# Three banks for the score tiles of attention, one-bank score buffers, and the scan's carries copied by VectorE

## The chip, the cores and the metric

The kernel runs on one core of a Trainium2 chip. The metric is the time of one execution on the device in microseconds (us). Times of the kernel before: 7412.1, 7414.97 and 7416.42, the median is 7414.97 us. The engines are named as in the profile: PE is TensorE, DVE VectorE, ACT ScalarE, POOL GpSimd, SP the queue that issues most transfers.

## The reference

A tower of three blocks runs over 8 images of 64 channels, 56 x 56. Each image becomes 3136 tokens of 64 channels and one class token, 3137 in all.

```python
def _L0_tok_ref(x, W1, b1, W2, b2, W3, b3):
    t = _unfold3x3(x)
    h1 = relu(einsum('bld,dc->blc', t, W1) + b1)
    s = sigmoid(einsum('blc,cd->bld', h1, W2) + b2)
    return einsum('bld,dc->blc', t * s, W3) + b3

def _mamba(x, ...):                    # 128 inner channels, 16 states, run forward and on flipped channels
    def step(h, inps):
        dt_t, B_t, C_t, u_t = inps
        dA = exp(dt_t[:, :, None] * A)
        h = dA * h + dt_t[:, :, None] * B_t[:, None, :] * u_t[:, :, None]
        y = einsum('bdn,bn->bd', h, C_t)
        return (h, y)

# feed-forward block: attention, then a mixture of 8 experts with 2 chosen
scores = einsum('bhtd,bhsd->bhts', q, k) / sqrt(HD)      # 4 heads of 16, 2 key heads, causal
att = softmax(where(causal, scores, -1e30), axis=-1)
y = einsum('bhts,bhsd->bhtd', att, v)

h = _L0_tok_ref(x, ...)
h = concatenate([cls_tok, h], axis=1)
h = h + _L0_attn_ref(_layernorm(h), ...)    # the two scans
h = h + _L0_ffn_ref(_layernorm(h), ...)     # attention and experts
```

## The kernel before

The program has four stages one behind the other: the tokens, the scan (`mamba_phase`), attention (`attn_phase`) and the experts. In each stage every engine has its own list of instructions, written out by hand with the step numbers at which tasks stand; semaphores count what is done. The change touches the scan and attention.

**The scan.** An image's time axis is cut into Q = 4 pieces of N = 785 columns. With the two directions that makes U = 8 units an image and 64 units in all; partitions are the 128 inner channels. Units with even and odd u are the forward and the backward direction, so unit u continues unit u - 2. A unit runs S = 16 steps, one for each state n. For most n, PE spreads row n of B over the partitions into the PSUM tile `PB`, DVE multiplies it by `du` in place (`input_term`, line 958), ACT writes the decay exp(dt * A) into `dA` (line 867), and DVE scans over the columns with both into `hs` (line 974). For n in `ON_POOL` (2, 6, 10, 14) POOL forms the input term in SBUF (line 1022) and ACT writes the decay into `PB`, so there is no DVE instruction ahead of that scan. POOL multiplies every `hs` by C (line 1028) and PE adds the 16 products up in PSUM. `gate` (line 980) on DVE ends a unit.

The last column of each of the 16 states has to be kept for unit u + 2. Before, ACT does it: `keep_carry`, line 872, copies one column of `hs` into `carry`, four steps behind the scan. For the first six of an image's eight units there is something to keep, which makes 16 x 6 x 8 = 768 copies. A scan waits through `car_r` until the carry of the `hs` buffer that it overwrites has been taken.

**Attention.** An image has 25 blocks of 128 tokens, in NJ = 7 groups j of up to 512 queries. Group j runs NS[j] steps (8, 16, 24, 32, 40, 48, 16, in all 184). The group starts at step 0, 8, 24, 48, 80, 120 and 168. A step e is one key block and one pair of heads. PE makes the transposed scores of both heads (`transposed`, line 1434) in `ST`, ACT takes the exponential into `E` (line 1574), and every second step PE multiplies the values in (`times_v`, line 1454). `ST` is two tiles of two PSUM banks each, so four half banks. Beside this run the tiles for the row maxima, of this image's later groups and of the next image: PE makes a tile of scores of up to 512 columns in one of two banks `MX` (`tile`, line 1411), DVE reduces it (line 1681). An image has 364 tiles, some two a step, spread by `tiles_before`.

The eighth bank, `MI`, is shared by tasks that follow each other in a fixed order: turning the maxima (`MT`, line 1402), the sums of the exponentials (`DEN`), the output projection (`PROJ`, at step 9 of a group), the transposition of the next image (`T`), its query and key projections in seven groups, plain (`Q`) and rotated (`R`), and its values (`V`). Each is a piece of PE work followed by a read of ACT or DVE; the next task waits for that read. The steps at which they stand are `TR0`, `QK0`, `V0`, `MTS`. A group's `Q` stands at step QK0[g], its `R` one step later. PE works through its list in order, so a task that waits for `MI` holds what stands behind it.

## Time and profile before

| | us |
|---|---|
| median of three runs | 7414.97 |
| the profiled execution, its own time | 7395.69 |
| its span | 7393.8 |
| PE busy | 6511.3 (88%) |
| DVE busy | 5640.0 (76%) |
| ACT busy | 4055.6 (55%) |
| POOL busy | 3118.5 (42%) |

The scan takes the span's time from about 540 to 3400 us, attention from about 3580 to 6260 us. A busy time counts the instructions of an engine; waits are outside of it. The busy time of PE counts a matmul until its last column has left, so two that follow closely overlap. The page's 40 slices show PE's granted clock at full speed for most of both stages.

### The profile page before, as it was taken

The numbers are of one execution on the slowest core, as the hardware profiler recorded it, in microseconds if no ns is written. First come the engines' busy times: TensorE is split into PE (matmuls) and PEld (weight loads), VectorE is DVE, ScalarE is ACT, GpSimd is POOL, SyncE is SP. The second block draws the span as 40 slices with busy tenths as digits, with TensorE's granted clock in tenths as the row PEclk, the third lists the DMA queues.
The fourth block names the chain that finished last, engine by engine and source line by source line (L and its number), as shares of the span: only waits on it lengthen the run. The fifth ranks groups of instructions, "written<-read, shape, count | busy, mean of one in ns | idle before, by whom it ended". The sixth has DMA issues, their size and how long they took to land. (4 is left out here: it accounts for less than half of the span.)

```text
span 7393.8 us, 108466 instructions
## 1 busy us (share of the span) xinstructions
PE 6511.3 (88%) x32797; PEld 2866.3 (39%) x32797; DVE 5640.0 (76%) x7505; ACT 4055.6 (55%) x5480; POOL 3118.5 (42%) x2209
## 2 busy tenths in 40 slices
PE   8878888888888888884898989898989998999999
PEld 3334444444444444442233333333333332333333
DVE  3339999999999999994878777777777784667676
ACT  4446666666666666661355545455555555445454
POOL 2118888888888888884101020201111100111111
PEclk9989999999999999996799999999999999999999
DMA  7515655555555556653010100001010100000000
GB/s 112 80 50 196 206 199 195 199 199 196 197 195 198 192 197 198 199 192 70 7 23 12 20 20 18 14 17 22 10 23 9 23 4 15 17 18 19 18 18 15
DMA packets 383757, 667.15 MB, mean 90 GB/s; under 512 B 251874, under 2 KB 261802, under 8 KB 382986
## 3 DMA queue, kind: packets, MB, share of 16 engines
q1 hardware_dynamic: 377162, 647.10, 29.1%
q0 software_dynamic: 3840, 12.85, 1.1%
q8 instruction: 259, 4.24, 0.2%
q14 instruction: 320, 2.62, 0.1%
q10 hardware_dynamic: 2176, 0.34, 0.0%
HBM read 591.41 MB, written 38.85 MB: 85 GB/s over the span
## 5 line engine op out<-in xcount | busy, mean ns | idle before, releaser
L1681 DVE TENSOR_REDUCE at_pm<-at_MX 128x1 f32<-128x512 f32 (+3 forms) x2912 | 1710.1, 625 | 458.3 <-PE at_MX L1411 342.5
L1574 ACT ACTIVATE at_E<-at_ST 128x1024 f32<-128x1024 f32 (+1 forms) x1472 | 1339.7, 923 | 1222.7 <-PE at_ST L1434 828.6
L1028 POOL TENSOR_TENSOR mb_hc<-mb_hs,mb_cs 128x785 f32<-128x785 f32 x1024 | 1746.0, 1714 | 393.2 <-DVE mb_hs L974 346.7
L735 PE MATMUL mb_PY<-mb_hc,mb_ident 128*128 128x512 f32 (+1 forms) x4096 | 1529.8, 510 | 0.0
L1411 PE MATMUL at_MX<-at_KS,at_QS 96*128 96x512 bf16 (+3 forms) x2912 | 1083.9, 376 | 195.1 <-DVE at_pm L1681 139.9
L974 DVE TENSOR_TENSOR_SCAN mb_hs<-mb_dA,mb_carry,mb_PB 128x785 f32<-128x785 f32 x576 | 1065.5, 1850 | 133.2 <-DVE mb_PB L958 97.1
L735 PEld LDWEIGHTS mb_PY<-mb_hc,mb_ident 128*128 128x128 f32 x4096 | 761.8, 197 | 630.6 <-issue 523.2
L1434 PE MATMUL at_ST<-at_QS,at_KS 98*128 98x512 bf16 (+3 forms) x3488 | 947.1, 332 | 39.7 <-DMA at_QS<-at_m 38.8
L958 DVE TENSOR_TENSOR mb_PB<-mb_du,mb_PB 128x785 f32<-128x785 f32 x768 | 738.2, 961 | 72.9 <-PE mb_PB L722 61.6
L1454 PE MATMUL at_PO<-at_E,at_V 128*32 128x512 f32 (+3 forms) x6976 | 723.2, 502 | 16.7 <-ACT at_O L1581 14.6
L1411 PEld LDWEIGHTS at_MX<-at_KS,at_QS 96*128 96x128 bf16 x2912 | 286.2, 99 | 1163.1 <-DVE at_pm L1681 979.4
L867 ACT ACTIVATE mb_dA<-mb_dt,mb_a_neg 128x785 f32<-128x785 f32 x768 | 714.3, 939 | 7.6 <-issue 4.8
L722 PE MATMUL mb_PB<-mb_bc,mb_sel 96*128 96x512 bf16 (+1 forms) x1536 | 393.2, 338 | 313.2 <-DVE mb_hs L974 307.8
L1813 POOL TENSOR_TENSOR at_Y<-at_O,at_rec 128x512 f32<-128x512 f32 (+1 forms) x56 | 64.3, 1149 | 1314.6 <-DVE at_rec L1695 1314.6
L2273 DVE TENSOR_TENSOR mo_hh<-mo_S,mo_H 128x1024 f32<-128x1024 f32 x300 | 365.8, 1220 | 251.9 <-PE mo_H L2053 169.5
L867 ACT ACTIVATE mb_PB<-mb_dt,mb_a_neg 128x785 f32<-128x785 f32 x256 | 234.0, 914 | 552.5 <-DVE mb_hs L974 552.5
L2144 ACT ACTIVATE mo_S<-mo_H 128x1024 f32<-128x1024 f32 x300 | 306.8, 1023 | 386.9 <-PE mo_H L2040 382.9
L1022 POOL TENSOR_TENSOR mb_dBs<-mb_du,mb_bs 128x785 f32<-128x785 f32 x256 | 473.7, 1850 | 0.1
L1434 PEld LDWEIGHTS at_ST<-at_QS,at_KS 98*128 98x128 bf16 x3488 | 318.6, 100 | 226.8 <-issue 73.0
L974 DVE TENSOR_TENSOR_SCAN mb_hs<-mb_dA,mb_PB 128x785 f32<-128x785 f32 x192 | 343.8, 1791 | 40.1 <-DVE mb_PB L958 27.3
L974 DVE TENSOR_TENSOR_SCAN mb_hs<-mb_PB,mb_carry,mb_dBs 128x785 f32<-128x785 f32 x192 | 351.7, 1832 | 7.1 <-ACT mb_carry L872 6.2
L2040 PE MATMUL mo_H<-mo_f,mo_wf 64*128 64x512 f32 x1200 | 341.5, 643 | 0.0
(252 smaller groups left out, 8328.9 us busy)
## 6 DMA issues: line engine op xcount, KB each, us to landing
mb_cs<-scratch_bc_rows SPq DMA_DIRECT2D x512, 785.0 KB, 4.4
mb_bs<-scratch_bc_rows SPq DMA_DIRECT2D x256, 392.5 KB, 4.4
tok_img<-in_x_dram SPq DMA_DIRECT2D x16, 784.0 KB, 14.1
at_QS<-at_parts SPq DMA_DIRECT2D x192, 52.0 KB, 2.2
at_QS<-at_parts SPq DMA_DIRECT2D x192, 48.0 KB, 2.1
at_X<-scratch_h SPq DMA_DIRECT2D x8, 800.0 KB, 5.6
mo_x<-scratch_x SPq DMA_DIRECT2D x50, 128.0 KB, 2.4
mo_h<-scratch_h SPq DMA_DIRECT2D x50, 128.0 KB, 2.5
```

What stands on the lines that cost most here:

```text
L722: mm = pe.matmul(PB[n % 2][:, lo:hi], sel[:, n, :], bc[u % 2][:, lo:hi], start=True, stop=True)
L735: mm = pe.matmul(PY[:, lo:hi], ident[:], hc[n % KB][:, lo:hi], start=False, stop=n == S - 1, skip_group_check=True)
L867: act.activation(dst, dt[k][:], ACT.Exp, scale=a_neg[k][:, n:n + 1]).then_inc(dA_r, 1)
L958: dve.tensor_tensor(PB[n % 2][:, 0:N], du[u % 2][:], PB[n % 2][:, 0:N], ALU.mult).then_inc(dB_r, 1)
L974: dve.tensor_tensor_scan(hs[n % KB][:], *terms, 0.0 if u < 2 else carry[k][:, n:n + 1], ALU.mult, ALU.add).then_inc(h_r, 1)
L1022: pool.tensor_tensor(dBs[at % 2][:], du[u % 2][:], bs[at % 2][:], ALU.mult).then_inc(dBs_r, 1)
L1028: pool.tensor_tensor(hc[n % KB][:], hs[n % KB][:], cs[:, n % KB, :], ALU.mult).then_inc(hc_r, 1)
L1411: mm = pe.matmul(MX[k][:, 0:w], QS[par][0:96, h, i * P:i * P + P], KS[par][0:96, h // 2, 512 * c:512 * c + w], start=True, stop=not diag)
L1434: mm = pe.matmul(dst, KS[par][:, kv, k * P:k * P + P], QS[par][:, h, a:a + w], start=True, stop=not diag)
L1454: mm = pe.matmul(PO[32 * h:32 * h + 32, oa:oz], V[par][:, k, kv, :], src[:, hh, a:z], start=k == 0, stop=k == min(4 * j + 3, NB - 1), skip ...
L1574: act.activation(E[(SOFF[j] + e) % 4][:, :, a:z], ST[(SOFF[j] + e) % 2][:, :, a:z], ACT.Exp, scale=SC).then_inc(e_r, 1)
L1681: dve.tensor_reduce(pm[:, i % 4, h, c:c + 1], MX[(TOFF[j] + n) % 2][:, 0:w], AX.X, ALU.max).then_inc(mx_r, 1)
```

## The change

**Carries.** ACT no longer has `keep_carry`. DVE has it, as a `tensor_copy` of the last column of `hs`, 128 x 1 float32 from SBUF to SBUF. It stands behind the next state's input term and ahead of the scan of that state. Where the state before was one of `ON_POOL`, two copies stand in the same place. The scan's wait for `car_r` now concerns the carry of unit u - 2 that it starts from.

**Rings of three.** `ST` becomes three tiles of one bank and `MX` three tiles of one bank. PE's score matmuls for one head now signal by themselves, ACT takes one exponential for each head, 512 columns at most, and PE waits for a bank before each head. `ring` gives the bank and `back` how far the last use of it lies back.

**Tasks of MI.** `R` stands two steps behind `Q`. The table `QK0`, `MTS`, `TR0` and `V0` move, and with them the reads and splits behind each.

```diff
         def carries(b, u, n):
-
-            if u >= Q * 2 - 2:
-                return (b * (U - 2) + (U - 2)) * S
-            return b * (U - 2) * S + (u * S + n + 1)
+            return b * (U - 2) * S + u * S + n + 1
...
-                def keep_carry(w, u, n):
-                    act.wait_ge(h_r, w * S + n + 1 + H_0)
-                    act.activation(carry[u % 2][:, n:n + 1], hs[n % KB][:, N - 1:N], ACT.Copy).then_inc(car_r, 1)
-
                 def unit(b, u, first, last):
                     w, q = b * U + u, u // 2
                     for n in range(S):
                         decay(w, u, n)
-                        if n >= 4 and u < U - 2:
-                            keep_carry(w, u, n - 4)
-                        if n < 4 and 0 < u < U - 1:
-                            keep_carry(w - 1, u - 1, S - 4 + n)
...
-                    if u > 0:
-                        dve.wait_ge(car_r, (carries(b, u, n - KB) if n >= KB else carries(b, u - 1, n + S - KB)) + CAR_0)
+                    if u > 1:
+                        dve.wait_ge(car_r, carries(b, u - 2, n) + CAR_0)
...
+                def keep_carry(w, u, n):
+                    if u < U - 2:
+                        dve.wait_ge(h_r, w * S + n + 1 + H_0)
+                        dve.tensor_copy(carry[u % 2][:, n:n + 1], hs[n % KB][:, N - 1:N]).then_inc(car_r, 1)
...
                         if n not in ON_POOL:
                             input_term(w, u, n)
+                            if n == 0 and u > 0:
+                                keep_carry(w - 1, u - 1, S - 1)
+                            if n > 1 and n - 1 in ON_POOL:
+                                keep_carry(w, u, n - 2)
+                            if n > 0:
+                                keep_carry(w, u, n - 1)
...
+    RING = 3
+
+    def ring(par, i, n):
+        return (par * n + i) % RING
+
+    def back(par, i, n):
+        wrapped = 2 * n % RING
+        return RING if par or i >= wrapped else wrapped
-    MTS = [n - 6 for n in NS]
+    MTS = [n - 8 for n in NS]
...
-    LN0, TR0, V0 = 2, 34, 92
+    LN0, TR0, V0 = 2, 32, 91
...
-    QK0 = [42, 49, 57, 63, 74, 80, 89]
+    QK0 = [44, 48, 59, 63, 67, 76, 80]
...
-                        if s == QK0[g] + 1:
+                        if s == QK0[g] + 2:
                             out.append((f"R{g}", 1))
...
-        ST = [ctx.enter_context(nc.psum_tensor(f"at_ST{k}", [P, 2, 512], F32)) for k in range(2)]
-        MX = [ctx.enter_context(nc.psum_tensor(f"at_MX{k}", [P, 512], F32)) for k in range(2)]
+        ST = [ctx.enter_context(nc.psum_tensor(f"at_ST{k}", [P, 512], F32)) for k in range(RING)]
+        MX = [ctx.enter_context(nc.psum_tensor(f"at_MX{k}", [P, 512], F32)) for k in range(RING)]
...
-                    pe.wait_ge(mx_r, m + 1)
+                    k, d = ring(par, TOFF[j] + n, NTI), back(par, TOFF[j] + n, NTI)
+                    pe.wait_ge(mx_r, m - d + 1 + 3)
...
-                    if hh == 0:
-                        pe.wait_ge(e_r, g + 1)
-                    k2 = (SOFF[j] + e) % 2
+                    i = 2 * (SOFF[j] + e) + hh
+                    k, d = ring(par, i, 2 * NSI), back(par, i, 2 * NSI)
+                    pe.wait_ge(e_r, 2 * g + hh - d + 1 + 4)
...
-                    if hh == 1:
-                        mm.then_inc(st_w, 1)
+                    mm.then_inc(st_w, 1)
...
-                    act.activation(E[(SOFF[j] + e) % 4][:, :, a:z], ST[(SOFF[j] + e) % 2][:, :, a:z], ACT.Exp,
-                                   scale=SC).then_inc(e_r, 1)
+                    for hh in range(2):
+                        act.wait_ge(st_w, 2 * g + hh + 1)
+                        act.activation(E[(SOFF[j] + e) % 4][:, hh, a:z], ST[ring(par, 2 * (SOFF[j] + e) + hh, 2 * NSI)][:, a:z], ACT.Exp,
+                                       scale=SC).then_inc(e_r, 1)
```

DVE in the scan stage, states 2 to 4 of a unit, before. The rows with `mb_hs` are the scans (the list prints them as SCALAR_TENSOR_TENSOR), those that write `mb_PB` the input terms, `mb_yz` the gate.

```order
L974 SCALAR_TENSOR_TENSOR mb_hs<-mb_PB,mb_carry,mb_dBs 128x785
L958 TENSOR_TENSOR mb_PB<-mb_du,mb_PB 128x785
L974 SCALAR_TENSOR_TENSOR mb_hs<-mb_dA,mb_carry,mb_PB 128x785
L958 TENSOR_TENSOR mb_PB<-mb_du,mb_PB 128x785
L980 TENSOR_TENSOR mb_yz<-mb_sz,mb_PY 128x785
L974 SCALAR_TENSOR_TENSOR mb_hs<-mb_dA,mb_carry,mb_PB 128x785
```

The same place of the changed kernel, where the lines are 963 for the scan, 947 for the input term, 974 for the gate and 969 for the copy:

```order
L963 SCALAR_TENSOR_TENSOR mb_hs<-mb_PB,mb_carry,mb_dBs 128x785
L947 TENSOR_TENSOR mb_PB<-mb_du,mb_PB 128x785
L969 COPY mb_carry<-mb_hs 128x1 x2
L963 SCALAR_TENSOR_TENSOR mb_hs<-mb_dA,mb_carry,mb_PB 128x785
L947 TENSOR_TENSOR mb_PB<-mb_du,mb_PB 128x785
L969 COPY mb_carry<-mb_hs 128x1
L974 TENSOR_TENSOR mb_yz<-mb_sz,mb_PY 128x785
L963 SCALAR_TENSOR_TENSOR mb_hs<-mb_dA,mb_carry,mb_PB 128x785
```

The copies of states 1 and 2 stand together ahead of the scan of state 3, and that of state 3 ahead of the gate and the scan of state 4.

PE in attention, the scores of one step (`at_ST`) and tiles for the maxima (`at_MX`), before; what a row waits for stands in brackets.

```order
L1411 MATMUL at_MX<-at_KS,at_QS 128x512 [waits at_mx_r]
L1424 REGISTER_ALU
L1434 MATMUL at_ST<-at_QS,at_KS 128x512 [waits at_e_r]
L1434 MATMUL at_ST<-at_QS,at_KS 128x512
L1408 REGISTER_ALU
```

And in the changed kernel, where these are lines 1419 and 1443:

```order
L1419 MATMUL at_MX<-at_KS,at_QS 128x512 [waits at_mx_r]
L1433 ISA
L1443 MATMUL at_ST<-at_QS,at_KS 128x512 [waits at_e_r]
L1433 REGISTER_ALU
L1443 MATMUL at_ST<-at_QS,at_KS 128x512 [waits at_e_r]
L1417 REGISTER_ALU
```

Each head's scores have a wait of their own now.

DVE in attention, the first projection group of the next image: `at_t` from `at_cos` reads `Q` out of `MI`, `at_t` from `at_sin` reads `R`, `at_m` is the second read of `MT`. Before:

```order
L1662 TENSOR_TENSOR at_t<-at_MI,at_cos 96x512
L1680 REGISTER_ALU
L1681 TENSOR_REDUCE at_pm<-at_MX 128x1
L1680 REGISTER_ALU
L1681 TENSOR_REDUCE at_pm<-at_MX 128x1
L1688 REGISTER_ALU
L1689 TENSOR_TENSOR at_m<-at_MI,at_m 4x512
L1660 REGISTER_ALU
L1662 TENSOR_TENSOR at_t<-at_MI,at_sin 96x512
```

In the changed kernel:

```order
L1671 TENSOR_TENSOR at_t<-at_MI,at_cos 96x512
L1689 REGISTER_ALU
L1690 TENSOR_REDUCE at_pm<-at_MX 128x1
L1689 REGISTER_ALU
L1690 TENSOR_REDUCE at_pm<-at_MX 128x1
L1689 REGISTER_ALU
L1690 TENSOR_REDUCE at_pm<-at_MX 128x1
L1689 REGISTER_ALU
L1690 TENSOR_REDUCE at_pm<-at_MX 128x1
L1669 REGISTER_ALU
L1671 TENSOR_TENSOR at_t<-at_MI,at_sin 96x512
```

Four reductions stand between the two reads of the projections in place of two, and the read of the maxima is no longer among them.

## Rows read from the trace of the kernel before

**Rows 1.** Windows by stage: start:end length, busy time of engines, clock, DMA.
```profile
540.00:3400.00 2860.00, 2466.58 (x8756) 1315.68 (x8756) 2589.35 (x1863) 1824.57 (x2716) 2424.84 (x1412) 0.94 0.59 195
3540.00:6600.00 3060.00, 2744.69 (x17748) 1044.53 (x17746) 2258.39 (x4008) 1601.58 (x1882) 413.34 (x397) 0.96 0.08 16
```

**Rows 2.** Windows inside attention, same columns.
```profile
3600.00:6200.00 2600.00, 2334.04 (x15495) 892.39 (x15497) 1989.78 (x3443) 1390.42 (x1627) 345.19 (x262) 0.97 0.08 16
6000.00:6100.00 100.00, 92.69 (x557) 31.27 (x555) 84.60 (x145) 54.53 (x62) 3.79 (x3) 1.00 0.02 5
```

**Rows 3.** Waits in attention, PE's and DVE's: total us, times, longest.
```profile
PE at_MX L1411 <- DVE at_pm L1681: 126.1, 229, 2.5
...
DVE at_pm L1681 <- PE at_MX L1411: 330.0, 574, 6.2
DVE at_pm L1681 <- PE at_MX L1414: 88.4, 134, 1.1
```

**Rows 4.** Timeline in attention: start, length, instruction [idle before <-releaser].
```profile
5102.51 1.06 PE L1454 MATMUL at_PO<-at_E,at_V 128*32 128x512 f32 x8
...
5103.51 0.39 PE L1411 MATMUL at_MX<-at_KS,at_QS 96*128 96x512 bf16 x1
...
5103.93 0.69 DVE L1681 TENSOR_REDUCE at_pm<-at_MX 128x1 f32<-128x512 f32 x1 [0.47 <-PE at_MX L1411]
...
5105.26 1.10 PE L1387 MATMUL at_MI<-at_T,at_w_qk 128*96 128x512 f32 x2 [1.37 <-DVE at_m L1689]
...
5106.96 0.60 ACT L1574 ACTIVATE at_E<-at_ST 128x512 f32<-128x512 f32 x1 [3.29 <-PE at_ST L1437]
```

**Rows 5.** Groups by form on ACT: count, busy us, mean ns.
```profile
L1574 ACT ACTIVATE at_E<-at_ST 128x1024 f32<-128x1024 f32 x1072 | 1078.3, 1023 | 858.4 <-PE at_ST L1434 747.1 <-PE at_ST L1437 109.7
...
L872 ACT ACTIVATE mb_carry<-mb_hs 128x1 f32<-128x1 f32 x768 | 143.7, 187 | 0.0
```

**Rows 6.** Groups by form on DVE: a short reduction.
```profile
L1684 DVE TENSOR_REDUCE at_negm<-at_pm 128x4 f32<-128x4 f32 x32 | 5.1, 158 | 1.1
```

**Rows 7.** Waits of DVE in the scan stage.
```profile
DVE mb_hs L974 <- DVE mb_PB L958: 124.4, 469, 0.3
...
DVE mb_hs L974 <- ACT mb_carry L872: 31.4, 112, 0.4
```

**Rows 8.** Timeline of DVE in the scan stage.
```profile
2004.63 0.96 DVE L958 TENSOR_TENSOR mb_PB<-mb_du,mb_PB 128x785 f32<-128x785 f32 x1
2005.87 1.79 DVE L974 TENSOR_TENSOR_SCAN mb_hs<-mb_dA,mb_PB 128x785 f32<-128x785 f32 x1 [0.28 <-DVE mb_PB L958]
2007.58 0.96 DVE L958 TENSOR_TENSOR mb_PB<-mb_du,mb_PB 128x785 f32<-128x785 f32 x1
2008.44 0.96 DVE L980 TENSOR_TENSOR mb_yz<-mb_sz,mb_PY 128x785 f32<-128x785 f32 x1
...
2011.02 0.96 DVE L958 TENSOR_TENSOR mb_PB<-mb_du,mb_PB 128x785 f32<-128x785 f32 x1
2012.26 1.79 DVE L974 TENSOR_TENSOR_SCAN mb_hs<-mb_dA,mb_PB 128x785 f32<-128x785 f32 x1 [0.28 <-ACT mb_carry L872]
```

**Rows 9.** Timeline of POOL, the same stretch.
```profile
2001.18 5.19 POOL L1028 TENSOR_TENSOR mb_hc<-mb_hs,mb_cs 128x785 f32<-128x785 f32 x3
...
2011.27 1.85 POOL L1028 TENSOR_TENSOR mb_hc<-mb_hs,mb_cs 128x785 f32<-128x785 f32 x1 [1.29 <-DVE mb_hs L974]
```

**Rows 10.** Timeline of the last stage: POOL, and DVE with two SBUF inputs.
```profile
6811.05 1.04 POOL L2335 TENSOR_TENSOR mo_fd<-mo_x,mo_rstd 128x512 f32<-128x512 f32 x1
...
6811.34 0.80 DVE L2245 TENSOR_TENSOR mo_m<-mo_eq,mo_top 128x32 f32<-128x32 f32 x1
```

**Rows 11.** Line 2245, one instruction per token group: durations.
```profile
L2245 DVE TENSOR_TENSOR mo_m<-mo_eq,mo_top x50: 191/694/914, 6291.0 to 7355.7; 128x32 f32<-128x32 f32 x50
```

**Rows 12.** Timeline of the first stage: a four-column copy beside POOL.
```profile
12.03 0.90 POOL L125 DMA_DIRECT2D tok_img<-in_x_dram  x1
12.46 0.47 DVE L351 COPY tok_h_edge<-tok_cls 128x4 f32<-128x4 f32 x1 [1.39 <-DMA tok_b<-in_L_tok_b_dram]
```

More of the change, by code:

```diff
@@ L1103, in attn_phase @@
     NTI = sum(NT)
-    assert NSI % 4 == 0 and NTI % 2 == 0
-    MTS = [n - 6 for n in NS]
+    assert NSI % 4 == 0
+    RING = 3
[5 more added lines that the diff above has]
+    MTS = [n - 8 for n in NS]
     LEAD = 96
-    EVEN = SOFF[NJ - 2] - 6
+    EVEN = SOFF[NJ - 2] - 8
     def tiles_before(s):
@@ L1338, in image @@
                             if not last:
-                                if s == QK0[3] + 7:
+                                if s == QK0[3] + 8:
                                     stack(b + 1, 1 - par, 0)
-                                if s == QK0[6] + 7:
+                                if s == QK0[6] + 8:
                                     stack(b + 1, 1 - par, 1)
@@ L1428, in transposed @@
                         if off is None:
-                            dst, a, w = ST[k2][:, hh, n * P:n * P + P], 512 * j, P
+                            dst, a, w = dst_bank[:, n * P:n * P + P], 512 * j, P
                             diag, dd = k == NB - 1, n * P
                         else:
-                            dst, a, w = ST[k2][:, hh, off:512], 512 * j + off, 512 - off
+                            dst, a, w = dst_bank[:, off:512], 512 * j + off, 512 - off
                             diag, dd = k >= 4 * j, off
@@ L1436, in transposed @@
                         if diag:
-                            mm = pe.matmul(ST[k2][:, hh, dd:dd + P], identb[:], mask_k[:], start=False, stop=True)
-                    if hh == 1:
-                        mm.then_inc(st_w, 1)
+                            mm = pe.matmul(dst_bank[:, dd:dd + P], identb[:], mask_k[:], start=False, stop=True)
+                    mm.then_inc(st_w, 1)
                 def times_v(b, par, j, e):
                     s = b * NJ + j
-                    pe.wait_ge(e_r, b * NSI + (SOFF[j] + e + 2 + 2))
+                    pe.wait_ge(e_r, b * (2 * NSI) + 2 * (SOFF[j] + e + 2) + 4)
                     if e == 0:
@@ L1566, in first_max, with exponential @@
                     act.activation(m1[:, 0:W[t.j]], MI[0:NH, 0:W[t.j]], ACT.Copy).then_inc(mi_r, 1)
-                def exponential(b, j, e):
+                def exponential(b, par, j, e):
                     g = b * NSI + (SOFF[j] + e)
-                    act.wait_ge(st_w, g + 1)
                     act.wait_ge(pv_w, g + 1)
@@ L1587, in image @@
                             s = SOFF[j] + e
-                            exponential(b, j, e)
+                            exponential(b, par, j, e)
                             if e == MTS[j] + 1 and not (last and j == NJ - 1):
@@ L1599, in image @@
                                 for g in range(NG):
-                                    if s == QK0[g] + 3:
+                                    if s == QK0[g] + 4:
                                         part(b + 1, 1 - par, g, 0, prev)
-                                    if s == QK0[g] + 5:
+                                    if s == QK0[g] + 6:
                                         part(b + 1, 1 - par, g, 1, prev)
@@ L1622, in _ @@
             def _(dve):
-                for s_, n_ in ((n_pool, 9), (n_dve, 3), (r_pool, 3), (e_r, 2), (pv_w, 4), (mx_r, 2), (fin, 3), (o_r, 1), (y_r, 1),
+                for s_, n_ in ((n_pool, 9), (n_dve, 3), (r_pool, 3), (e_r, 4), (pv_w, 4), (mx_r, 3), (fin, 3), (o_r, 1), (y_r, 1),
                                (x2_out[0], 16), (x2_out[1], 16)):
@@ L1680, in tile @@
                     dve.wait_ge(mx_w, m + 1)
-                    dve.tensor_reduce(pm[:, i % 4, h, c:c + 1], MX[(TOFF[j] + n) % 2][:, 0:w], AX.X, ALU.max).then_inc(mx_r, 1)
+                    dve.tensor_reduce(pm[:, i % 4, h, c:c + 1], MX[ring(par, TOFF[j] + n, NTI)][:, 0:w], AX.X, ALU.max).then_inc(mx_r, 1)
                     if h == NH - 1 and c == i // 4:
-                        dve.wait_ge(mx_r, m + 1 + 2)
+                        dve.wait_ge(mx_r, m + 1 + 3)
                         dve.tensor_reduce(negm[par][:, i, :], pm[:, i % 4, :, 0:c + 1], AX.X, ALU.max,
```

8 lines of the change are left out of this document (4 added, 4 removed).

## The prediction

> **What bounds the kernel now.** I read the windows by stage first, then the waits of each stage, then the timeline at the places where the edits stand. Two stages are touched. The scan stage runs from 540 to 3400 us, attention from about 3580 to 6260 us; together they are three quarters of the span [rows 1].
>
> In the scan stage VectorE (DVE) is the bound: it is busy for 2589 of 2860 us, 91%, with GpSimd (POOL) at 2425 (85%) and ScalarE (ACT) at 1825 (64%) [rows 1]. What is left of DVE's time is mostly one short hole that repeats: an input term (L958) is followed by the scan that reads it (L974), and the scan starts 1.24 us after the input term did, although that took 0.96 [rows 8]. Between two instructions that do not depend on each other the distance is 0.86 (2007.58 to 2008.44). The hole is listed as 0.28 us of idle time, 469 times behind DVE itself (124.4 us) and 112 times behind ACT's carry (31.4 us) [rows 7, 8].
>
> In attention no engine is full. Over 2600 us TensorE (PE) shows 2334, DVE 1990 (76.5%) and ACT 1390 us [rows 2]. PE and DVE wait for each other through the two banks of MX: DVE idles 330.0 + 88.4 us for a tile of scores, in 708 waits of 0.59 on average, and PE 126.1 us for a bank [rows 3]. So this is a loss of coupling. The timeline shows the two ways in which DVE runs dry [rows 4]. PE spends 1.06 us on the values (L1454), the two tiles made before run out, and the next reduction starts after 0.47 us idle. Further on, a projection (L1387) stands in front of tiles in PE's queue and waits for the shared bank MI, 5105.26 at the end of an idle time that DVE's own work on MI ended.
>
> **Attention: three banks for MX, and the tasks of MI moved.** No instruction on PE or DVE is added or taken away. A third bank lets one more tile stand ready, which is one reduction of 0.69 us more before DVE runs dry, against a mean wait of 0.59 us: it covers the short waits, not the long ones (the longest is 6.2) [rows 3, 4]. The second half of a projection now follows two steps behind the first. Before, groups at steps 57 and 89 met the output projection, and those at 42 and 74 the turn of the maxima; none does now, so MI is free more often when PE comes to it. What DVE can reach when it is fed steadily is in the same trace: in the window from 6000 to 6100, where the last image has no projections of a next image, DVE is busy for 84.60 of 100 us [rows 2]. If all of attention ran at that share, 1989.78 us of DVE work would take 1989.78 / 0.846 = 2352 us in place of 2600. Outside that window, from 3580 to 3600 and 6200 to 6260, are some 75 us which I leave alone. The gain is 248 us. Its bounds: if PE's own wait for banks is all that goes, it is 126 us [rows 3]; if DVE came to the 90.5% at which it runs where it is the bound [rows 1], 1990 / 0.905 = 2199, 401 us. Below zero nothing in the MX part speaks, as every wait for a bank comes later than before by one tile.
>
> **Attention: the score banks ST.** Two double banks (four half banks) become three single ones, and one exponential of 1024 columns becomes two of 512. ACT pays for it: 2 x 0.60 in place of 1.02, which is 0.18 us a step, 1472 steps, 265 us at most [rows 4, 5]. ACT has 1210 us idle of 2600 [rows 2], so it would stand at 1390 + 265 of 2352, 70%, and is no bound. What is on the path is the tighter ring: PE's second half of step e now waits for the exponential of the first half of step e - 1; before, it had two whole steps. An exponential can start as soon as its own half is there, which gives part of it back. When ACT is at another task (0.6 us for a copy of 512 columns such as L1581 and L1566) PE may stand still for about that long; 30 such tasks an image, 8 images, 0.6 us is 144 us if nothing hides them, nothing if the ring does. I take 10 us, near the lower end, since ACT now waits for PE and not PE for ACT, 3.29 us before one exponential [rows 4].
>
> **The scan stage: carries on DVE.** ACT loses 768 copies of one column (143.7 us, mean 187 ns) [rows 5]; it is not the bound, so that is worth nothing by itself. DVE gets the 768 copies. 48 of 64 units keep carries; each has 12 places between an input term and its scan, 8 with one copy and 4 with two, 576 places in all. The copy waits for a scan that ended before the input term began, so this wait costs nothing. The nearest duration is the shortest DVE row, 158 ns [rows 6]. A copy issued 0.86 after the input term started is done by 1.02, before the 1.24 at which the scan starts anyway; two are done by about 1.18, if each takes its full 0.16. So the cover is the hole of 0.28 us and the cost is 0. If the hole did not cover them at all it would be 768 x 0.158 = +121 us. The other end: the 31.4 us behind ACT's carry would go, but there the hole behind the input term comes last anyway. I take 0 and keep -31 and +121. The register work is the same on both sides.
>
> **Sum.** The profiled execution took 7395.69 us (span 7393.8). 7395.7 - 248 + 10 + 0 = 7157.7. The median of the three runs is 7414.97, 19 us above the profiled one, so the forecast is 7177 us. Its own range is 7080 to 7280.
>
> **A rival on the slower side: the copy is held by POOL.** DVE's new copy reads SBUF and writes SBUF, while every DVE instruction of the stage until now has an operand in PSUM. The trace shows such holding in other stages. In the last stage a DVE instruction with two inputs in SBUF starts at 6811.34 and ends at 6812.14, 0.05 after POOL's instruction (6811.05 + 1.04) has ended; the same instruction takes 191 ns at least and 694 in the median [rows 10, 11]. In the first stage a copy of four columns, SBUF to SBUF, takes 0.47 us and ends at 12.93, when POOL's descriptor work (12.03 + 0.90) ends [rows 12]. In the scan stage POOL is busy for 85%. In the two places of the timeline: POOL's three products end at 2006.37, so the scan at 2005.87 would start some 0.53 later; the product from 2011.27 ends at 2013.12, and the scan at 2012.26 would start 0.9 later [rows 8, 9]. I take 0.65 a place, nearer to the lower, as POOL would be waiting more often: 576 x 0.65 = +374 us, between 305 and 518. With attention as forecast that is 7177 + 374 = 7551 us. It decides from 0.43 us a place (248 / 576); below that attention's gain is larger. Against it: the copy that was held had four columns, this one has one, and no row shows a DVE copy of a single column. As the evidence for holding is strong and the evidence that this shape is held is missing, it gets 0.30.
> The Trainium skill, "SBUF — State Buffer", section Who interferes with whom, says that a VectorE instruction in a two-port mode and a GpSimd instruction exclude each other for a whole instruction, and that copies can enter such a mode. The same skill, "VectorE: DVE Perf Modes", section What auto-detection actually checks, has the engine take it for one source and a destination in SBUF if the outermost non-unit dimensions are both even or equal; the four-column copy agrees with that, and a single column has no such dimension, which leaves it open. Taken as "equal" the rule gives the 7551 of this rival, taken as "none" the 7177.
>
> **A rival: attention gains only half.** PE's queue stays in order, and what ends DVE's long waits is PE's own work and MI, not a bank. Then only PE's 126.1 us goes: 7395.7 - 126 + 10 + 19 = 7299 us. For it: waits up to 6.2 us, which a bank cannot cover. Against: 708 waits of 0.59 on average.
>
> **A rival: DVE becomes the bound.** At 90.5% the gain is 401: 7395.7 - 401 + 10 + 19 = 7024 us. For it: the window of 84.6% still has two banks, so three could do better than it [rows 2]. Against: MI and image ends keep both waiting.
>
> **Chances.** Forecast 0.45, held copies 0.30, half the gain 0.13, DVE as bound 0.12. Each but the second is faster; I move 0.03 to slower for what I can't see and 0.04 to no change (within 0.2%, 15 us, which is about what timing can tell here), and 0.04 of the second to faster. Faster 0.67, within 0.2% 0.04, slower 0.29. The range over the cases is 7050 to 7590: it leaves out most of the DVE-bound case and the costlier part of the held copies.
>
> **What would show it.** In the scan stage: the copies at 0.16 to 0.2 us each and the stage 2860 us long within 30 is the forecast; copies of 0.5 us and more that end with a POOL instruction, and a stage of 3200, is the rival. In attention: a stage some 240 us shorter, DVE busy near 85%, its waits for MX at less than half of 418 us, exponentials 2944 times at about 0.6. If waits of PE at ST for ACT go above 60 us, the smaller ring costs more than taken. The forecast is wrong if DVE's share in attention stays under 80%, or if the scan stage moves by more than 60 us.

## The result, and the profile after

| | median of runs (us) | lowest to highest | profiled execution |
|---|---|---|---|
| before, 4 runs | 7413.53 | 7397.04 to 7416.42 | 7395.69 |
| after, 4 runs | 7215.52 | 7215.25 to 7219.57 | 7215.6 |

The ratio after/before is 0.9739, 95% interval 0.9722 to 0.9756: 198 us less, or 2.6%. The forecast was 7177 with an own range of 7080 to 7280. The sign and the likeliest case came out, and the size is 38 us short. That the difference is so small is partly luck: attention's terms missed by 80 us, and the terms that were put at 0 for the scan and at +19 for the median missed the other way, by 22 and 19 us.

Where the time went is read from the stages' first and last instructions in the two traces, which differ by 180 us as profiled. The scan stage, from its first input term to the end of its last scan, became 22 us shorter (2809.1 to 2787.0), the first 96 score tiles ahead of attention's loop 16 (70.5 to 54.9), and the loop itself, from the first exponential to the last, 143 (2673.4 to 2530.6). The other stages are unchanged.

First the page's rows of busy time and its costliest groups in the two stages, of the kernel after. Columns of a group: count, busy us, mean ns, idle us before it and what ended most of that.

```profile
PE 6401.4 (89%) x32797; PEld 2879.1 (40%) x32797; DVE 5645.5 (78%) x8273; ACT 4058.4 (56%) x6184; POOL 3119.0 (43%) x2209
...
L1583 ACT ACTIVATE at_E<-at_ST 128x512 f32<-128x512 f32 (+3 forms) x2944 | 1412.6, 550 | 1008.7 <-PE at_ST L1443 703.7
L1690 DVE TENSOR_REDUCE at_pm<-at_MX 128x1 f32<-128x512 f32 (+3 forms) x2912 | 1681.0, 623 | 370.8 <-PE at_MX L1419 245.3
```

There are 2944 exponentials as announced, and the 2144 of them that have the full 512 columns take 0.600 us in the mean. The windows of the kernel after, one over the scan stage and one over attention, columns as in [rows 1, 2]:

```profile
540.00:3360.00 2820.00, 2457.47 (x8755) 1314.75 (x8755) 2626.48 (x2624) 1755.18 (x1946) 2423.75 (x1408) 0.95 0.59 197
3560.00:6020.00 2460.00, 2245.89 (x15557) 908.23 (x15559) 1961.32 (x3449) 1464.56 (x3050) 345.78 (x262) 0.97 0.08 17
```

VectorE's share in attention is 1961.32 / 2460 = 79.7%, where [rows 2] had 76.5% and the forecast took 84.6%. The granted clock is the same in attention (0.97), so the clock explains none of it. The waits of attention, same window (total us, times, longest), against [rows 3]:

```profile
DVE at_pm L1690 <- PE at_MX L1419: 240.5, 328, 10.9
...
PEld at_ST L1443 <- ACT at_E L1583: 133.5, 399, 1.3
...
DVE at_pm L1690 <- PE at_MX L1422: 97.7, 142, 3.6
...
PE at_ST L1443 <- DMA at_QS<-at_m: 70.0, 7, 10.4
...
PE at_MX L1419 <- DVE at_pm L1690: 60.2, 104, 2.4
```

DVE's waits for a tile fell in number from 708 to 470, but only from 418.4 to 338.2 us in total, where the forecast wanted less than half of 418: short ones went, long ones stayed and the longest grew from 6.2 to 10.9. PE's wait for a bank halved. One row has no counterpart in [rows 3]: PE waits 70.0 us in 7 pieces, up to 10.4, for a *transfer*, the maxima that are copied into `QS`. It was there before as well, but smaller, and the prediction did not look at it. From the waits of the kernel before, attention (3580 to 6260):

```profile
PE at_ST L1434 <- DMA at_QS<-at_m: 38.8, 8, 5.4
PEld at_ST L1434 <- ACT at_E L1574: 31.8, 65, 0.8
```

The second of these rows belongs to the ring ST: weight loads for a score bank that wait for an exponential. It counts the whole stage; the kernel after has 133.5 us in the window above and 162.0 in the whole stage.

What stands in front of that transfer is read from the timeline of the queue that issues it (SP, after; start, length, instructions). The first `stack` of the next image issues 36 transfers, of which the last twelve are shown, and then come two with the maxima, of which the first is shown:

```profile
4663.45 2.48 SPq L1319 DMA_DIRECT2D at_QS<-at_parts  x4
4665.97 1.22 SPq L1323 DMA_DIRECT2D at_KS<-at_parts  x2
4667.24 2.48 SPq L1319 DMA_DIRECT2D at_QS<-at_parts  x4
4669.76 1.22 SPq L1323 DMA_DIRECT2D at_KS<-at_parts  x2
4671.10 0.65 SPq L1328 DMA_DIRECT2D at_QS<-at_m  x1
```

And PE at the same place, after:

```profile
4663.45 0.39 PE L1419 MATMUL at_MX<-at_KS,at_QS 96*128 96x512 bf16 x1
4673.65 1.03 PE L1443 MATMUL at_ST<-at_QS,at_KS 98*128 98x512 bf16 x2 [9.80 <-DMA at_QS<-at_m]
```

Here a transfer takes 0.62 us to issue (2.48 / 4), the 36 of them from 4647.58 to 4670.99, and PE stands for 9.80 us until the maxima behind them have landed. In the kernel before the same place cost 5.21 us:

```profile
4771.15 1.03 PE L1434 MATMUL at_ST<-at_QS,at_KS 98*128 98x512 bf16 x2 [5.21 <-DMA at_QS<-at_m]
```

There the maxima were due at step 75, five steps behind `stack` (step 70). The new table brings them to step 73 (`MTS` is two steps earlier) and puts `stack` at 71, so two steps are between them. How much of the longer wait is the table's is read from the runs below.

In the scan stage, DVE's timeline, after, is to be held against [rows 8]: the copy (L969) now stands between an input term (L947) and its scan (L963).

```profile
2011.99 0.96 DVE L947 TENSOR_TENSOR mb_PB<-mb_du,mb_PB 128x785 f32<-128x785 f32 x1
2012.86 0.15 DVE L969 COPY mb_carry<-mb_hs 128x1 f32<-128x1 f32 x1
2013.04 1.79 DVE L963 TENSOR_TENSOR_SCAN mb_hs<-mb_dA,mb_PB 128x785 f32<-128x785 f32 x1
```

At this place the scan starts 1.05 us after the input term, not 1.24. It is not so everywhere: over the 529 places with one or two copies and nothing else between term and scan, a quarter start at 1.05 or earlier, the median is 1.14, and a quarter stay at 1.235 or more; before, the median over the 705 places without a gate was 1.24. All 768 copies have nearly the same length, by the listing of their line (after; shortest/median/longest in ns):

```profile
L969 DVE COPY mb_carry<-mb_hs x768: 139/148/155, 565.8 to 3259.3; 128x1 f32<-128x1 f32 x192
```

No copy was held. DVE's waits in front of a scan, after, beside [rows 7]:

```profile
DVE mb_hs L963 <- DVE mb_PB L947: 32.1, 117, 0.3
DVE mb_hs L963 <- ACT mb_PB L864: 28.0, 106, 0.4
DVE mb_hs L963 <- DVE mb_carry L969: 18.5, 97, 0.3
```

The wait for DVE's own input term fell from 124.4 us in 469 pieces to 32.1 in 117. Two others take part of its place. These are idle times behind the copy, so most of the fall is time that the copy now fills and not time gained.

### The profile page after: what moved, and what is told of

Same layout as the page of the kernel before. It is cut to its first block and busy times, and to the rows that moved or that the text cites. A ratio compares the mean times of both kernels' runs of the same rounds, so it can differ in the third digit from the quotient of the medians.

```text
span 7213.7 us, 112723 instructions
## 1 busy us (share of the span) xinstructions
PE 6401.4 (89%) x32797; PEld 2879.1 (40%) x32797; DVE 5645.5 (78%) x8273; ACT 4058.4 (56%) x6184; POOL 3119.0 (43%) x2209
## 5 line engine op out<-in xcount | busy, mean ns | idle before, releaser
L1583 ACT ACTIVATE at_E<-at_ST 128x512 f32<-128x512 f32 (+3 forms) x2944 | 1412.6, 550 | 1008.7 <-PE at_ST L1443 703.7
L1690 DVE TENSOR_REDUCE at_pm<-at_MX 128x1 f32<-128x512 f32 (+3 forms) x2912 | 1681.0, 623 | 370.8 <-PE at_MX L1419 245.3
L1419 PE MATMUL at_MX<-at_KS,at_QS 96*128 96x512 bf16 (+3 forms) x2912 | 1063.2, 372 | 93.2 <-DVE at_pm L1690 62.7
L963 DVE TENSOR_TENSOR_SCAN mb_hs<-mb_dA,mb_carry,mb_PB 128x785 f32<-128x785 f32 x576 | 1065.3, 1849 | 90.7 <-DVE mb_PB L947 30.8
L1443 PE MATMUL at_ST<-at_QS,at_KS 98*128 98x512 bf16 (+3 forms) x3488 | 946.1, 331 | 88.6 <-DMA at_QS<-at_m 73.5
L947 DVE TENSOR_TENSOR mb_PB<-mb_du,mb_PB 128x785 f32<-128x785 f32 x768 | 737.6, 960 | 80.6 <-PE mb_PB L719 68.8
L864 ACT ACTIVATE mb_dA<-mb_dt,mb_a_neg 128x785 f32<-128x785 f32 x768 | 696.3, 939 | 6.0 <-issue 3.0
L1443 PEld LDWEIGHTS at_ST<-at_QS,at_KS 98*128 98x128 bf16 x3488 | 314.8, 98 | 388.4 <-ACT at_E L1583 162.0
L963 DVE TENSOR_TENSOR_SCAN mb_hs<-mb_PB,mb_carry,mb_dBs 128x785 f32<-128x785 f32 x192 | 351.7, 1832 | 7.2 <-ACT mb_PB L864 7.2
L963 DVE TENSOR_TENSOR_SCAN mb_hs<-mb_dA,mb_PB 128x785 f32<-128x785 f32 x192 | 343.8, 1791 | 12.6 <-ACT mb_dA L864 1.8
```

Source lines behind the costliest of these rows:

```text
L864: act.activation(dst, dt[k][:], ACT.Exp, scale=a_neg[k][:, n:n + 1]).then_inc(dA_r, 1)
L947: dve.tensor_tensor(PB[n % 2][:, 0:N], du[u % 2][:], PB[n % 2][:, 0:N], ALU.mult).then_inc(dB_r, 1)
L963: dve.tensor_tensor_scan(hs[n % KB][:], *terms, 0.0 if u < 2 else carry[k][:, n:n + 1], ALU.mult, ALU.add).then_inc(h_r, 1)
L1419: mm = pe.matmul(MX[k][:, 0:w], QS[par][0:96, h, i * P:i * P + P], KS[par][0:96, h // 2, 512 * c:512 * c + w], start=True, stop=not diag)
L1443: mm = pe.matmul(dst, KS[par][:, kv, k * P:k * P + P], QS[par][:, h, a:a + w], start=True, stop=not diag)
L1583: act.activation(E[(SOFF[j] + e) % 4][:, hh, a:z], ST[ring(par, 2 * (SOFF[j] + e) + hh, 2 * NSI)][:, a:z], ACT.Exp, scale=SC).then_inc(e_r, 1)
```

## The experiments

The four theories at the start were: (1) attention gives the gain and the scan change a little, because the copy fills the hole behind the input term; (2) the missing part of attention's gain stands behind `stack` in SP's queue; (3) it is eaten by the tighter ring ST; (4) a copy of one column is not held by POOL while one of two is. Times are medians; the median of the kernel before is that of the same session (7405.01, 7403.81 or 7404.60).

### The parts by themselves

**The scan change alone** (the kernel before with the edits to `carries`, `keep_carry` and the scan's wait; the diff of those lines stands ahead of the prediction).

> The scan stage of the changed kernel with attention as before. In the changed kernel's trace attention's first exponential starts 37 us earlier than before, and a scan behind an input term and one copy starts 1.05 us after the input term, where it was 1.24. Theory 1 (the copy fills the hole and shortens it, 576 places by 0.19 less some loss): 37 us faster, 7377. Rival (the 37 us come from elsewhere, as the memory or the image loads): within 10 us of before.

Measured: 7386.51 (9 runs, 7377.94 to 7396.53) against 7405.01, ratio 0.9975 (0.9965 to 0.9985), 18 us less. So the gain is real and small, half of what was expected. The larger figure in the expectation had counted the 16 us that the three banks take off the first tiles, which stand between the two stages, as the scan's.

**Attention's change alone** (the kernel after, with the scan stage of before).

> Attention of the changed kernel with the scan as before. Theory 1: attention's 143 us are its own, 7270. Rival: the two stages' gains depend on each other and this gives well under 130.

Measured: 7232.77 against 7405.01, ratio 0.9772 (0.9756 to 0.9789), 172 us less, where 143 were expected: that figure was the loop's alone and left the 16 us in front of it out. With the scan's 18 that is 190 of 198, and the other 8 are about the difference between the sessions' medians of the kernel before (7413.53 and 7405.01). The two add up.

**The rings alone** (the kernel before with both rings of three, and the old places of MI's tasks).

```diff
-    MTS = [n - 8 for n in NS]
+    MTS = [n - 6 for n in NS]
-    QK0 = [44, 48, 59, 63, 67, 76, 80]
+    QK0 = [42, 49, 57, 63, 74, 80, 89]
-                        if s == QK0[g] + 2:
+                        if s == QK0[g] + 1:
```
(against the kernel after; the other steps of a group go back by one too, and the scan stage is that of before)

> Scan as before, attention with rings of three, but the table of MI's tasks as before (QK0, MTS, TR0, V0, R one step behind Q). Theory 1: the rings carry the gain, and the table takes something back, because the maxima's two small transfers now stand behind the 36 transfers of the first stack in SP's queue (PE waits 70 us in all for them, 35 before): 150 us faster or more, 7260. Rival: the table is the larger part of the gain: under 90 us faster.

Measured: 7270.38, ratio 0.9819 (0.9802 to 0.9835), 135 us less. The rings carry most of the gain, but it is short of the 150 that was expected, and the reason given there did not hold: the old table did not spare the wait for the maxima. It is longer than the 38.8 us before with the rings alone:

```profile
PE at_ST L1443 <- DMA at_QS<-at_m: 51.9, 8, 7.4
```

**The table alone** (the kernel before with the new places, old banks).

> Scan as before, attention with two banks for MX and two double banks for ST as before, but with the changed table of MI's tasks. Theory 1: the transfers behind the stack cost about 35 us and the better spacing gives some of it back: between 20 slower and 20 faster. Rival (spacing is half of the gain): 60 us faster or more.

Measured: 7419.51 (10 runs), ratio 1.002 (1.001 to 1.003), 15 us *more*. Its wait for the maxima is this row, against 38.8 before. That is 19 us more, which is enough for its loss, though no run shows that the two are the same:

```profile
PE at_ST L1434 <- DMA at_QS<-at_m: 58.1, 8, 8.1
```

With the old banks the new places bring nothing to set against that. With the rings they bring 7270.4 - 7232.8 = 38 us.

### The two rings apart

**MX back to two banks**, all else as after; and the same **with four half banks for ST**:

```diff
-        MX = [ctx.enter_context(nc.psum_tensor(f"at_MX{k}", [P, 512], F32)) for k in range(RING)]
+        MX = [ctx.enter_context(nc.psum_tensor(f"at_MX{k}", [P, 512], F32)) for k in range(2)]
```
```diff
-        ST = [ctx.enter_context(nc.psum_tensor(f"at_ST{k}", [P, 512], F32)) for k in range(RING)]
+        ST = [ctx.enter_context(nc.psum_tensor(f"at_ST{k}", [P, 512], F32)) for k in range(4)]
```

> The changed kernel with two banks for MX in place of three; all else as changed. Theory 1 (the third bank of MX is what lets PE and DVE run apart): most of attention's gain goes, slower than the changed kernel by 120 us or more, 7335 and up. Rival (the earlier exponentials of one head and the table carry the gain): within 40 us of the changed kernel.

> The changed kernel with two banks for MX and four single banks for ST. Against the run with two and three this is the price of the smaller ring of ST. Theory 1: the ring of three costs little, 10 us in the prediction, so this one is at most 20 us faster than that with two and three. Rival (PE's waits for exponentials, now 133 us of weight loads, are on the path): 40 us faster or more.

Measured: with two MX banks 7400.17 (ratio 0.9997, 0.9987 to 1.0008), so taking the third bank of MX away costs 7400.2 - 7215.5 = 185 us. Without it nothing is left of the whole change. With ST at four besides, 7376.84 (0.9971, 0.9959 to 0.9982): the fourth half bank is worth 23 us, a little over the 20 of the expectation, and that is the price of the tighter ring as long as MX has two banks. With three the ring's waits are longer (162.0 us of weight loads in the whole stage, 92.2 here), and since the eight banks do not suffice for three and four, its price there was not measured. The waits of these two kernels in attention (3560 to 6260), for tiles of MX and for banks of ST, first with three half banks and then with four:

```profile
DVE at_pm L1690 <- PE at_MX L1419: 316.7, 470, 8.8
DVE at_pm L1690 <- PE at_MX L1422: 139.2, 209, 5.0
...
PEld at_ST L1443 <- ACT at_E L1583: 92.2, 218, 0.8
...
PE at_ST L1443 <- ACT at_E L1583: 8.3, 30, 0.3
```
```profile
PEld at_ST L1443 <- ACT at_E L1583: 45.9, 128, 0.8
```

With the fourth half bank 55 us of waits go (92.2 + 8.3 against 45.9), of which 23 show in the time. That the third MX bank works where the prediction put it is seen in the first two rows, the two-bank kernel's waits of DVE: 456 us in 679 pieces, against 338 us in 470 in the kernel after (3560 to 6080).

### The queue in front of the maxima

**The first `stack` one step behind the maxima** (step 74 for 71), in the kernel after. No transfer is added or taken away.

```diff
-                                if s == QK0[3] + 8:
+                                if s == SOFF[3] + MTS[3] + 2:
                                     stack(b + 1, 1 - par, 0)
```

> The changed kernel with the first stack of transfers put one step behind the maxima of group 4 (step 74 in place of 71) in SP's list; nothing else moves. In the changed kernel's trace PE stands still for 9.8 us at step 80 of each of seven images until the maxima's transfer lands. Theory 1 (it stands behind the 36 transfers of the stack in SP's queue): 50 to 70 us faster than the changed kernel, 7155. Rival (the maxima are late for another reason, or PE then waits for DVE at the same place): under 15 us.

Measured: 7136.80 (7129.47 to 7139.91), ratio 0.9642 (0.9626 to 0.9658): 79 us below the kernel after by the medians, 72 by the ratios to each session's before, more than the 50 to 70 expected. SP's timeline at the same turn of this kernel, with the maxima now ahead of `stack`:

```profile
4615.73 0.60 SPq L1328 DMA_DIRECT2D at_QS<-at_m  x1
4616.38 0.58 SPq L1329 DMA_DIRECT2D at_QS<-at_m  x1
4617.10 3.36 SPq L1319 DMA_DIRECT2D at_QS<-at_parts  x4
```

Its wait for that transfer over the whole program, and its attention window:

```profile
PE at_ST L1443 <- DMA at_QS<-at_m: 3.5, 1, 3.5
```
```profile
3560.00:5900.00 2340.00, 2197.46 (x15354) 893.74 (x15358) 1935.50 (x3413) 1438.39 (x2999) 347.16 (x262) 0.98 0.09 17
```

The wait is gone (73.5 us in the whole program of after, 3.5 here), VectorE's share is 1935.50 / 2340 = 82.7%, and attention's loop takes 2446.0 us where it took 2673.4 before: 227 less, near the 248 of the forecast. But that holds a kernel with a cleared queue against one without, and the next run shows how much of it the kernel before could have had by itself.

**The same step in the kernel before** (76 for 70).

> The kernel before with its first stack moved from step 70 to one step behind the maxima of group 4 (step 76). Its PE waits for these maxima 38.8 us in all. Theory 1 (the queue of SP is the cause there too): 30 to 40 us faster than before, 7368. Rival: under 10 us.

Measured: 7351.74, ratio 0.9927 (0.9912 to 0.9942), 53 us less, where 30 to 40 were expected, with 3.5 us of such a wait left in its trace. So a loss of 53 us was in the kernel before already, two thirds or more of the 72 to 79. Its loop takes 2629.0 us, so with the queue cleared in both kernels the change shortens the loop by 183 us and the tiles in front of it by 16. The 53 are 14 us more than the 38.8 of the wait; that DVE and ACT run dry behind PE's long stall and lose more than the stall itself would explain it, but no run isolates that.

**The old places with rings, scan change and `stack` behind the maxima:**

> The scan's change and the rings of three, with the old table of MI's tasks and the first stack behind the maxima (step 76). Against the late stack with the new table (7137) this is what the new table is worth once SP's queue is out of the way. Theory 1: the spacing of Q and R and the steps without collisions are worth 40 us or more: 7180 and up. Rival: the table is worth nothing of its own: within 15 us of 7137.

Measured: 7171.94, ratio 0.9686 (0.9671 to 0.9701). The kernel with the new places and the same `stack` is at 7136.8, so the new places of MI's tasks are worth 35 us (33 by the ratios) where SP's queue is out of the way. That is less than the 40 us or more that were expected, and the 38 seen with the rings again. The table therefore helps once the third MX bank is there, and by the same amount whether SP's queue is cleared or not. PE's wait for the maxima is 22 us longer with it (73.5 against 51.9), and no run shows that in the time.

What made the stall dearer is seen in the loops of the traces, each with and without `stack` behind the maxima: 2673.4 and 2629.0 before, so 44 us; 2555.6 and 2479.8 with the rings and the old table, 76; 2530.6 and 2446.0 after, 85. The same attention code differs by up to 7 us between two traces. So most of the growth came with the rings and little, if any, with the table. That engines which wait less for each other have less idle time to hide a stall in would explain it; no run isolates that.

### The copies of the scan stage

**Two columns for one**, in the kernel after. The second column is the carry; the first is never read.

```diff
-        carry = [sb(f"carry{k}", [P, S]) for k in range(2)]
+        carry = [sb(f"carry{k}", [P, 2 * S]) for k in range(2)]
-                                           0.0 if u < 2 else carry[k][:, n:n + 1], ALU.mult, ALU.add).then_inc(h_r, 1)
+                                           0.0 if u < 2 else carry[k][:, 2 * n + 1:2 * n + 2], ALU.mult, ALU.add).then_inc(h_r, 1)
-                        dve.tensor_copy(carry[u % 2][:, n:n + 1], hs[n % KB][:, N - 1:N]).then_inc(car_r, 1)
+                        dve.tensor_copy(carry[u % 2][:, 2 * n:2 * n + 2], hs[n % KB][:, N - 2:N]).then_inc(car_r, 1)
```

> The changed kernel with a carry copy of two columns in place of one; the scan reads the second of them. Theory 1 (a copy of more than one column is held while POOL works, one of a single column is not): the copies take 0.5 us and more each, and the scan stage becomes 300 us longer or more, 7500. Rival (no copy as short as this is held in the scan stage): the copies take 0.16 us and the time is within 10 us of the changed kernel.

Measured: 7617.45, ratio 1.0290 (1.0273 to 1.0307), slower than before by 214 us and than after by 402. The listing of the copies, then POOL and DVE at one place of this kernel:

```profile
L969 DVE COPY mb_carry<-mb_hs x768: 153/950/1844, 568.4 to 3668.3; 128x2 f32<-128x2 f32 x192
```
```profile
2001.13 1.91 POOL L1014 TENSOR_TENSOR mb_du<-mb_dt,mb_xc 128x785 f32<-128x785 f32 x1
```
```profile
2001.94 1.12 DVE L969 COPY mb_carry<-mb_hs 128x2 f32<-128x2 f32 x1
2002.98 1.84 DVE L963 TENSOR_TENSOR_SCAN mb_hs<-mb_dA,mb_carry,mb_PB 128x785 f32<-128x785 f32 x1
```

The copy ends at 2003.06, with POOL's product (2003.04), and its median is 950 ns for 148. It is no single case: 574 of the 768 copies take more than 0.25 us, and every one of them ends within 0.06 us of the end of a POOL instruction. From the first input term to the last scan the stage is 3195.5 us long, 408 more than after. So the rival of the held copies describes a real mechanism, and its price of 374 us (305 to 518) meets the 402; what decided against it here is the shape, one column. The Trainium skill, "VectorE: DVE Perf Modes", section What auto-detection actually checks, makes the two-port mode depend on the outermost non-unit dimensions being even or equal. With the prediction's reading "none" for a single column, both kernels agree with it: one column 139 to 155 ns, two columns 153 to 1844.

**Copies that nobody reads, in the kernel before.** The carries stay on ACT; DVE gets 704 one-column copies (11 places in each of 64 units) between input term and scan.

```diff
+                def filler(w, n):
+                    dve.wait_ge(h_r, w * S + n + 1 + H_0)
+                    dve.tensor_copy(spare[:, n:n + 1], hs[n % KB][:, N - 1:N])
...
                             input_term(w, u, n)
+                            if n > 0:
+                                filler(w, n - 1 - (n - 1 in ON_POOL))
```

> The kernel before, whose carries stay on ACT, with a copy of one column from the scan's output to a tile that nobody reads, by DVE, between an input term and its scan (11 places in each of 64 units). The result is that of before. Theory 1 (what gains in the scan stage is that an instruction stands between the input term and the scan that reads it): the scan starts 1.05 us after the input term in place of 1.24, and the time is that of the run with the scan's change alone or a little less, 15 to 30 us faster than before. Rival (the gain is that ACT has no carries left and is earlier with the decays): no gain, or a loss.

Measured: 7370.39 (7366.39 to 7373.85), ratio 0.9952 (0.9939 to 0.9966): 34 us *less* than before for 704 instructions more. The timeline of DVE in this kernel:

```profile
2013.41 0.96 DVE L959 TENSOR_TENSOR mb_PB<-mb_du,mb_PB 128x785 f32<-128x785 f32 x1
2014.28 0.15 DVE L980 COPY mb_spare<-mb_hs 128x1 f32<-128x1 f32 x1
2014.55 1.79 DVE L975 TENSOR_TENSOR_SCAN mb_hs<-mb_dA,mb_PB 128x785 f32<-128x785 f32 x1
```

Here the scan starts 1.14 us behind the term, not 1.24. Since ACT still does the carries, an instruction in between is enough for the scan's gain, and ACT's relief is not needed for it.

### What the experiments point to

**`stack` behind the maxima, and fillers in the 16 units that keep no carries:**

```diff
                 def keep_carry(w, u, n):
+                    if u >= U - 2:
+                        dve.wait_ge(h_r, w * S + n + 1 + H_0)
+                        dve.tensor_copy(spare[:, n:n + 1], hs[n % KB][:, N - 1:N])
                     if u < U - 2:
```

> The changed kernel with the first stack behind the maxima (as in the run with the late stack) and one-column copies, to a tile that nobody reads, also in the 16 units that keep no carries. Theory 1: 192 more places by 0.1 to 0.19 us, of which the scan stage gave back a third when the carries moved: 5 to 10 us below the late stack's 7137, and 280 below before. Rival: these units wait for something else and the copies change nothing, or cost up to 5 us.

Measured: 7121.27 (7115.52 to 7132.30), ratio 0.9618 (0.9605 to 0.9632): 283 us below before, 94 below the kernel after. Against the kernel with `stack` alone moved it is 16 us less, but the two ran in different sessions and their intervals overlap a little, so this last step is likely and not settled. The expectation was 5 to 10 us.

## Why the prediction was right, and where it was not

**The bound and the third bank of MX: right.** PE and DVE lose time by coupling, and a third bank takes the short waits away. Taking it out costs 185 us, more than the "half the gain" rival's 126 and less than the 401 of "DVE becomes the bound".

**The term -248 for attention: the step that failed.** Measured are -158 (143 in the loop, 16 in front of it). By the prediction's own mark, DVE's share under 80%, this term was wrong: 79.7%. The step was "if all of attention ran at that share". The 84.6% of [rows 2] come from 6000 to 6100 us, where the last image runs and there is no `stack` of a next image. So the sum took a stall as gone that the change leaves where it was, PE's wait behind the 36 transfers in SP's queue, and no term of the sum had it. Of the 90 us that are missing, 44 to 53 are this loss as the kernel before had it (the loops of the traces, and the medians). Some 20 to 40 more came with the change, as the same stall costs 72 to 85 us in the kernel after; that is a difference over several sessions. "No instruction on PE or DVE is added or taken away" was true and did not help to see it, as the stall is a place in a DMA queue. The 75 us outside the window that the prediction "left alone" do not explain it. With `stack` behind the maxima the window's share is 82.7%, and loop and front are 243 us shorter than before; against a kernel before with the same repair it is 199 (183 + 16). This 199 is what the banks, the ring and the table are worth by themselves.

The Trainium skill, "DMA: Bandwidth & Descriptors", section Issuing engines are not separate DMA queues, calls the time that a sequencer needs to start a transfer usually small relative to the transfer itself. For one transfer the trace agrees: the median time from issue to landing is 2.2 us for a transfer of `at_parts`, against some 0.6 for the issue. But 36 starts in a row, 23.4 us, were in front of a small one that PE waited for, and moving them was worth 72 to 79 us.

**The term +10 for ST: too small, inside its bounds (0 to 144).** The fourth half bank is worth 23 us with two MX banks. The mark that the prediction set, PE's waits at ST for ACT above 60 us, was passed on the weight loads (162.0 us in 441 pieces, 31.8 in 65 before), though that row counts stalls that the matmul queue behind it partly hides. ACT's price was well under the 265 us that the prediction gave as the most: it got 74 us busier (1390.42 in [rows 2], 1464.56 in the window of after), and was no bound. The same four half banks with split exponentials, new table and scan change came to 27 us below before, where table (+15) and scan (-18) give 3 below; that leaves some 24 us for exponentials that start as soon as their half is there, so that split and ring together would come to about nothing. That is a difference of sums over several sessions, worked out and not tested.

**The term 0 for the scan: wrong in kind, small in size.** The prediction had the copy hidden in a hole of fixed size, with the scan at 1.24 in any case. The hole is not fixed: with a short instruction in it the scan starts at 1.05 to 1.24, with a median of 1.14. The cover also counted 576 places as holes; at 47 of them the gate stands between term and scan as well, and there the copy costs 0.06 us (1.745 to 1.805). The gain is 18 to 22 us, inside -31 to +121 and within the 30 us given for the stage.

**+19 for the median: not there.** The kernel after ran within 4 us of its profiled time; the first runs of the kernel before lay at the upper end of what later sessions gave (7405.01, 7403.81, 7404.60).

**Held copies: rightly a rival, rightly not the forecast, for the reason given.** The shape decided, and the sign of the whole change hung on it.

In sum: for attention the forecast was -248 + 10 = -238 and the run shows -158, 80 us short; the scan's 0 became -22 and the median's +19 fell away. 80 - 22 - 19 is the 38 us by which the forecast was off, within rounding.

**What stays open.** DVE's waits in front of a scan fell by 92 us in all (124.4 + 31.4 + 15.1 before; 32.1 + 28.0 + 18.5 after), yet the stage by only 22. The distances from start to start account for it: from input term to scan the mean over 705 places fell from 1.207 to 1.164 us, 30 us in all; at the 63 places with a gate it rose, 3 us in all; and from a scan to the next term it rose too, 6 us in all. The rest of the 92 is time in which the copy now works. Why a scan behind a short instruction starts sooner, and why not at every place, is not shown, only that it does. Not shown either is why the rings make the same stall in SP's queue dearer.

## What to carry to other kernels

When you extrapolate a busy share from one window, list first what the window leaves out: here it had no next image, and the stall behind that image's transfers was counted as gone. Look into every queue for such a stall, the DMA queues first: a few dozen small transfers in a row delay an urgent one by up to their number times the issue time, and the fix is to order the urgent one first. It pays before the change as well as after it, so repair it in both before you say what the change is worth. Where two engines wait for each other in many short pieces through two buffers, a third pays far more than a better order of the work, and the order pays only after it. Before moving a tiny copy to VectorE beside a busy GpSimd, look at its shape: one column was free here and two columns cost 402 us.

## What the runs showed of the hardware

- A DVE copy of one fp32 column, SBUF to SBUF, takes 139 to 155 ns beside a POOL that is busy for 86% of the stage. One of two columns takes 153 to 1844; 574 of 768 took more than 250, and each of these ended with a POOL instruction (within 0.06 us).
- In the scan stage a scan that needs the input term in front of it starts 1.24 us after it in the median, for 0.96 of work. With one or two copies of one column between them the median is 1.14 (1.05 to 1.24 in most places), and 704 useless copies made the program 34 us faster.
- A transfer of `at_parts` takes 0.59 us of SP's queue to issue in the median of 576 (0.51 to 1.85), and 36 in a row took 23.4.
- The third 512-column bank between PE and DVE was worth 185 us here, and the fourth half bank between PE and ACT 23 us (with two MX banks).
